# Squares without a break in the setup, and other places for rope, the context squares and two ternary chunks in the attention turns

### Which function is being tuned?

```python
def reference(x, ctx_4096, L0_attn_w_q, ..., L0_xattn_weight, L0_ffn_w_gate, L0_ffn_w_up, L0_ffn_w_down):
    x = _layernorm(x + _L0_attn_ref(x, ...), axis=-1)         # q, k, v = x @ w.T; rope; causal softmax; @ w_out.T
    x = _layernorm(x + _L0_xattn_ref(x, ctx_4096, ...), axis=-1)
    x = _layernorm(x + _L0_ffn_ref(x, ...), axis=-1)
    return x

# _L0_xattn_ref
    sim = jnp.stack([_cosine_sim(embedding, emb_l), _cosine_sim(embedding, embedding), _cosine_sim(embedding, emb_r)], axis=1)
    ...
    out = jnp.einsum('bit,oi->bot', inp_unf * att, w_flat)
# _L0_ffn_ref
    def _weight_quant(w):
        scale = jnp.clip(jnp.mean(jnp.abs(w)), EPS)
        wq = jnp.clip(jnp.round(w / scale), -1.0, 1.0) * scale
        ...
    gate = jax.nn.silu(_bitlinear(x, w_gate))
    up = _bitlinear(x, w_up)
    return _bitlinear(gate * up, w_down)
```

### Which lines change?

In the setup, ScalarE squares all tiles of the first matrix without a break, then makes the high part of item 1's x, then squares the second matrix without a break, and only then begins the high parts of the weights, between which it squares the third matrix. TensorE's sums of squares go to a bank for each matrix and come after other tiles of the projections, and VectorE makes the factors of the second matrix after three tiles of the first matrix's split. In the turns, VectorE takes the maximum of the first half's scores before the first rope; ScalarE squares the context after the second half's exponentials; VectorE sums these squares after the third rope; and of the six ternary chunks the fifth takes the sixth's place between the halves of the output, while the sixth goes to the end of the turn.

```diff
-        NORM = 7
+        NORM = 4
 ...
-                nc.tensor.matmul(ps[:, NORM, KT * m:KT * (m + 1)], ones, wsq[:, m], start=True, stop=True) \
+                nc.tensor.matmul(ps[:, NORM + m, 0:KT], ones, wsq[:, m], start=True, stop=True) \
 ...
-                    if t == (KT - 1, KT - 2, KT - 3)[m]:
+                    if t == (KT - 1, 4, 5)[m]:
                         w_total(m)
 ... (ScalarE, turn)
                 exps(0)
                 if last:
                     conv_high_part(0, 1)
-                act.wait_ge(ctx_loaded, b * 32 + 32)
-
-                act.wait_ge(dots_ready, b)
-                nc.scalar.square(sq[:], ctx9[:]).then_inc(ctx_squared, 1)
                 square_wo(2, 5)
 ...
                 exps(1)
                 square_wo(5, KT)
+                act.wait_ge(ctx_loaded, b * 32 + 32)
+
+                act.wait_ge(dots_ready, b)
+                nc.scalar.square(sq[:], ctx9[:]).then_inc(ctx_squared, 1)
 ... (ScalarE, setup)
             for n in range(KT):
                 square(n)
-                if n == 1:
-                    high_x(1)
+            high_x(1)
+            for n in range(KT, 2 * KT):
+                square(n)
             for n in range(2 * KT):
-                square(n + KT)
                 if n in SPLITS_ACT:
                     high_w(n)
+                if n < KT:
+                    square(n + 2 * KT)
 ... (VectorE, turn)
+                mask_max(0)
                 if has_next:
                     rope(b + 1, 0)
-                mask_max(0)
 ...
                 mask_max(1)
 ...
-                dve.wait_ge(ctx_squared, b + 1)
-                dve.wait_ge(sims_ready, b)
-                nc.vector.reduce_sum(nsq[:], sq[:], AX_X).then_inc(norms_ready, 1)
                 cut_chunk(0)
                 normalise(1)
                 if has_next:
                     rope(b + 1, 2)
+                dve.wait_ge(ctx_squared, b + 1)
+                dve.wait_ge(sims_ready, b)
+                nc.vector.reduce_sum(nsq[:], sq[:], AX_X).then_inc(norms_ready, 1)
                 oT_low_part(0)
 ...
                 cut_chunk(3)
-                cut_chunk(4)
                 if has_next2:
                     x_undo(2)
                     low_x(b + 2)
 ...
                     if c == 0:
-                        cut_chunk(5)
+                        cut_chunk(4)
 ...
                 nc.vector.tensor_scalar(xres, xres, mv[:, 0:1], rstd[:, 1:2], ALU.subtract, ALU.mult) \
                     .then_inc(x1_ready, 1)
+                cut_chunk(5)
 ... (VectorE, setup)
-            split_w(0, range(KT))
+            split_w(0, range(3))
             w_factors(1)
+            split_w(0, range(3, KT))
             first_rope(2)
```

More of the change, by code:

```diff
@@ L1143, in turn @@
                     .then_inc(x1_ready, 1)
+                cut_chunk(5)
             def w_factors(m):
                 dve.wait_ge(w_norm, m + 1)
-                st.wait(st.done(nc.vector.reduce_sum(wnorm[:, m, 0:1], ps[:, NORM, KT * m:KT * (m + 1)], AX_X)))
+                st.wait(st.done(nc.vector.reduce_sum(wnorm[:, m, 0:1], ps[:, NORM + m, 0:KT], AX_X)))
                 nc.vector.tensor_scalar(wnorm[:, m, 0:1], wnorm[:, m, 0:1], 1e-36, None, ALU.max).then_inc(w_norm_sum, 1)
```

### What does the profiler show before the change?

How to read it: one execution, slowest core, us unless ns; L and a number is a source line. 1 busy time by engine, 2 the same in 40 slices (tenths; PEclk the granted TensorE clock), 3 DMA queues, 4 the chain that set the end, 5 groups by cost and what they waited for, 6 DMA issues and landing times.

```text
span 1496.7 us, 23086 instructions
## 1 busy us (share of the span) xinstructions
PE 1385.3 (93%) x7576; PEld 693.7 (46%) x7576; DVE 1123.8 (75%) x1895; ACT 539.1 (36%) x1107; POOL 247.2 (17%) x270
## 2 busy tenths in 40 slices
PE   6787999999999999999999978999999999999996
PEld 2343555555445444444444544444444444444443
DVE  2885564456398788788888847888888888888884
ACT  4764644565423223313313323223223222222221
POOL 1122122212131221321321412000000000000000
PEclk9898999999999999999999988999999999999999
DMA  9413544454434434434334249222222222222200
GB/s 368 196 33 96 195 152 153 133 189 153 153 100 142 159 99 148 152 104 165 130 120 150 78 122 282 71 71 70 81 84 82 76 70 84 70 70 70 70 14 29
DMA packets 63571, 178.92 MB, mean 120 GB/s; under 512 B 15360, under 2 KB 26672, under 8 KB 63536
## 3 DMA queue, kind: packets, MB, share of 16 engines
q1 hardware_dynamic: 63536, 178.48, 36.7%
HBM read 153.02 MB, written 25.43 MB: 119 GB/s over the span
## 4 chain that ended last, share of the span: by engine, by line
issue 48%; PE 21%; DVE 12%; POOL 7%; DMA 5%; ACT 3%; SPq 2%; DVEq 0%; POOLq 0%; ACTq 0%
PE ps L479 18%; DMA ctx<-ctx 5%; DVE below L1019 2%; PE ps L470 2%; POOL simw L1327 2%; PE ps L571 1%; POOL q L1302 1%; DVE weights L999 1%; ACT prob L733 1%; DVE rope_s L856 1%; POOL k L1280 1%; ACT tern L805 1%; PE ps L553 1%; DVE dot L1099 1%; POOL rstd L1297 1%
## 5 line engine op out<-in xcount | busy, mean ns | idle before, releaser
L479 PE MATMUL ps<-weights,xT 128*128 128x512 f16 x2160 | 483.3, 380 | 7.5 <-DVE weights L1118 6.3
L479 PEld LDWEIGHTS ps<-weights,xT 128*128 128x128 f16 x2160 | 208.4, 98 | 251.7 <-issue 7.8
L624 PE MATMUL ps<-weights 128*128 128x512 fp8e4 (+1 forms) x1536 | 300.0, 357 | 0.9 <-issue 0.9
L624 PEld LDWEIGHTS ps<-weights 128*128 128x128 bf16 x1536 | 146.8, 98 | 155.9 <-issue 1.4
L479 PE MATMUL ps<-weights 128*128 128x512 f16 x768 | 172.2, 385 | 7.1 <-issue 5.7
L650 PE MATMUL ps<-weights 128*128 128x512 fp8e4 x704 | 157.4, 380 | 0.0
L825 ACT ACTIVATE weights<-ps,xscale 128x512 f32<-128x512 f32 x96 | 61.7, 643 | 251.4 <-PE ps L624 251.4
L733 ACT ACTIVATE prob<-prob,negmax,undo 128x128 f32<-128x128 f32 x256 | 122.7, 483 | 34.6 <-DVE negmax L1038 34.6
L479 PEld LDWEIGHTS ps<-weights 128*128 128x128 f16 x768 | 75.3, 99 | 101.7 <-issue 13.8
L667 ACT COPY qkT<-ps 128x512 f32<-128x512 f32 x64 | 34.4, 589 | 205.3 <-PE ps L470 205.3
L1297 POOL TENSOR_TENSOR rstd<-rstd,expo 128x1 f32<-128x1 f32 x32 | 17.4, 542 | 536.0 <-DVE rstd L928 536.0
(11 more groups left out here) (142 smaller groups left out, 1811.1 us busy)
## 6 DMA issues: line engine op xcount, KB each, us to landing
wch<-w_ffn SPq DMA_DIRECT2D x96, 688.0 KB, 4.2
wch<-sim_scratch SPq DMA_DIRECT2D x96, 128.0 KB
ternary_scratch<-tern SPq DMA_DIRECT2D x48, 172.0 KB, 1.9
ctx<-ctx SPq DMA_DIRECT2D x16, 512.0 KB
weights<-x SPq DMA_DIRECT2D x16, 512.0 KB, 10.2
x_scratch<-weights SPq DMA_DIRECT2D x16, 512.0 KB, 2.9
weights<-x_scratch SPq DMA_DIRECT2D x16, 512.0 KB, 3.3
out<-k SPq DMA_DIRECT2D x16, 512.0 KB, 2.6
```

The costliest lines, as they stand in the source:

```text
L479: ins = nc.tensor.matmul(ps[:, bank], partsT[:, a, t], weights[:, t, w, half * HALF:(half + 1) * HALF], start=(t == 0 and a + w == 0), sto ...
L624: ins = nc.tensor.matmul(ps[:, 2 * w + a, 0:n], xqT[:, t], w8m[:, t, at:at + n], start=(t == 0), stop=(t == KT - 1))
```

### What were the times without the change?

| what | us |
|---|---|
| time before, median of 3 runs (1495.33 to 1499.22) | 1496.32 |
| the profiled execution's own time | 1498.48 |
| span of its profile | 1496.7 |
| TensorE busy in the span | 1385.3 (93%) |
| VectorE busy | 1123.8 (75%) |
| ScalarE busy | 539.1 (36%) |
| GpSimd busy | 247.2 (17%) |

### What did the forecast say?

TensorE was taken to set the attention's pace, with about 4 us of waits in a 54.55 us cut turn. Cut turns 23 us plus setup 5 gave 28: 1496 less 28 is 1468 us, range 1459 to 1480.

### Faster or slower?

Run time went down by 1.4%.

The changed kernel took 1475.26 us (median of four runs, 1474.19 to 1476.87) beside 1496.12 us before (the median with a fourth run; the three runs above gave 1496.32): 20.9 us less, a ratio of 0.9858 with a 95% interval of 0.9841 to 0.9875.

The account below looks back on a forecast made before the run.

Parts of the forecast that it names:

- The cut turns, 23 us: In the cut turns: each falls from 54.55 to about 51.7 us, 2.8 us less, times 8, gives 23.
- The context's step: In the cut turns: context squares no longer stand before the transposes' copy, nor their sum before VectorE's first chunk; no separate size.
- with the maximum ahead of rope, the probabilities come some 1.3 us earlier: In the turns: taking the maximum before rope brings exponentials and normalised probabilities some 1.3 us earlier, cutting TensorE's wait for them.
- The wait for the bank: In the output product: with the fifth chunk moved, its first half is read before the next projection wants its bank; 6.3 us waits.
- The slower rival named in the prediction: Sixth chunk at the turn's end delays next maximum, x1 store and context load: 1.5 us per cut turn, 1503 us; slower 0.04.
- The setup, 5 us: In the setup: TensorE's sum no longer waits 4.56 us for ScalarE's squares; estimated gain 5 us.
- gain at VectorE's entry into the first turn: At the end of the setup: VectorE enters the first turn an estimated 5 us earlier, counted fully in the total.

### Why was the prediction right in sum, and where its terms were off?

The prediction gave 1468 us (1459 to 1480); the change took 1475.26. The direction and the place were right; 20.9 us came in place of 28. The difference lies in the setup, of whose 5 us some 0.7 were left after turn 0, and in 2.0 us lost behind the turns.

**Main cause.** In the cut turns the context squares on ScalarE waited for a load that could be issued only after the turn before had scaled x1; the issue came 3.5 us behind that scaling, and from the issue to the squares took 10.1 us. Behind the squares stood ScalarE's copy of the transposed probabilities, for which TensorE waited 1.0 us, and their sum on VectorE, for which VectorE waited 1.8 us with the rest of its turn behind it, up to the next x1 scaling. That made a loop, and it set the turn. With the squares and their sum moved back, and nothing else changed, a cut turn fell from 54.64 to 52.58 us and the time by 13.4 us (1484.25 beside 1497.69, ratio 0.9911, 0.9891 to 0.9931). That is most of the measured gain. The rest of the cut turn's fall, to 51.76 us, is the maximum and the chunks together, which gain only behind this move: with the setup's part and this move, adding the maximum gives 52.23 us and adding the chunks 52.84. Whether the squares or their sum held the loop more was not tested.

**The cut turns, 23 us: right in size.** They gave 22.7 us over eight turns (20.6 with turn 14, into which the last of the moved chunks now falls), and the turn that was forecast at 51.7 us measured 51.64 in the trace. A hit that close is partly luck: the prediction put the turn without waits at 50.5 us and guessed the 1.2 us of waits that would be left. The terms behind it were not all right. The prediction took TensorE's waits one by one, as if each could be removed for itself. The context's step held. The step "with the maximum ahead of rope, the probabilities come some 1.3 us earlier" did not: the sixth chunk now stands ahead of the maximum, which begins 3.7 us behind the x1 scaling in place of 2.0, and TensorE still waits 1.4 us a cut turn for them (8.1 us in six turns). Alone, that move changed nothing (ratio 0.9998, 0.9986 to 1.001), because ScalarE then waited longer for the context: 50.7 us over seven turns in place of 42.2. The wait for the bank (0.95 us) did go, but the chunks' move alone made the kernel 14.6 us slower, and the whole change without it could not be told from the whole change (0.9859 and 0.9858 of the time before).

**The slower rival named in the prediction is real, and was disarmed.** It said that the sixth chunk at the end would hold back the DMA queue and the context load, for 1.5 us a turn and 1503 us in all. With the chunks moved alone that happened: the load was issued 8.7 us after the x1 scaling in place of 3.5, a cut turn took 56.51 us, 1.9 more, and the time was 1512.31 us beside 1497.69. In the whole change the load is as late (8.6 us behind the scaling), but the context squares stand behind the second exponentials: from 450 to 800 us ScalarE waits 9.0 us for the load in place of 42.2, and VectorE no longer waits for the squares (12.5 us before, 25.8 with the chunks moved alone).

**The setup, 5 us: the term that failed.** VectorE's first row in turn 0 came at 80.96 us in place of 84.22, 3.3 us earlier, not 5. The prediction let the wait of TensorE's sum (4.56 us) pass straight on to that entry. The sum of squares was indeed ready 2.9 us earlier (26.16 in place of 29.09), but GpSimd takes the root next, and it began that only at 29.48 us, 0.75 earlier than before. The timeline of GpSimd after the change:

```profile
19.62 0.35 POOL L1291 PARTITION_ALL_REDUCE xfit<-xfit  x1 [11.31 <-DVE xfit L874]
29.48 0.59 POOL L1296 TENSOR_TENSOR wnorm<-wnorm,expo 128x1 f32<-128x1 f32 x1 [9.51 <-issue]
```

The 9.51 us before it are put down to no other engine; a like gap follows GpSimd's all-reduce in turn 0 (118.83 us, next row at 126.22), and why is not shown. This row sets the size of the lead: in the four traced kernels with the new setup it begins at 28.79 to 30.75 us, and VectorE enters turn 0 at 80.25 to 82.22, 51.5 us later each time.

And the step "gain at VectorE's entry into the first turn" was carried to the end unpaid: at the end of turn 0 the lead was 0.7 us. The timeline of VectorE there has the new waits:

```profile
104.24 1.35 DVE L1080 TENSOR_REDUCE nsq<-sq 128x9 f32<-128x1152 f32 x1 [2.41 <-ACT sq L769]
107.37 0.69 DVE L1054 TENSOR_TENSOR weights<-ps,weights 128x512 f16<-128x512 f32 x1 [1.78 <-ACT weights L741]
109.42 0.69 DVE L852 SCALAR_TENSOR_TENSOR rope_c<-ps,cosb 128x512 f32<-128x512 f32 x1 [1.36 <-POOL q L1283]
```

In turn 0 ScalarE has three squares of the output weights between the exponentials and the context. With the context's move alone, turn 0 ended 1.7 us later than before. With the setup's part alone, the entry was 2.0 us earlier and the end of turn 0 0.9 in the traced execution, the slowest of ten (1497.33 us); the median of that kernel was 1494.44 us beside 1497.69.

These waits are not the whole account. With the rope put back ahead of the maximum and all else as changed, VectorE has the same three waits (2.40, 1.78 and 1.35 us), enters at 80.92 us and ends turn 0 at 143.49, 2.8 us earlier than before. So between these two traces the maximum's move spends 2.1 us of the lead. Some 0.9 of it goes where a low part of the weights falls beside GpSimd's addition, 2.17 us in place of 1.28; the other 1.2 go in the output product of turn 0, shown here as before, changed, and changed with the rope put back:

```profile
130.89 12.47 PE L479 MATMUL ps<-weights 128*128 128x512 f16 x48 [5.69 <-issue]
129.48 13.16 PE L479 MATMUL ps<-weights 128*128 128x512 f16 x48 [6.81 <-issue]
128.53 12.00 PE L479 MATMUL ps<-weights 128*128 128x512 f16 x48 [6.40 <-issue]
```

The second share may be chance in part: the kernel without the chunks' move, which runs the changed code up to turn 6, took 12.86 us for this product and ended turn 0 at 144.58.

**Given back behind the turns: 2.0 us, which had no term.** Turns 14 and 15 and the second phase together are 1.6 us longer than before (-0.4 and +2.0). VectorE's first weighing in the second phase waits 2.90 us for a load of x1, 1.09 before:

```profile
911.03 1.22 DVE L957 SCALAR_TENSOR_TENSOR weights<-weights,wch 128x1024 f32<-128x1024 f32 x1 [2.90 <-DMA weights<-x_scratch]
```

Its issue stands behind the loads of the ternary weights and of the cosines in the in-order queue, which took 28.7 us from the first of them to it (872.62 to 901.28 us) and 28.0 before, though turn 15 itself had become shorter. No experiment was made for this, and the wait does not carry over one to one: with the context's move alone it is 2.37 us, but the second phase only 0.5 us longer than before. The cause stays open.

### What carries over to other kernels?

TensorE's waits in a steady turn can't be added up as gains: find the loop that closes from turn to turn in the chain of waits (here x1 scaling, DMA queue, context load, squares, their sum, the rest of VectorE's turn), and ask of each part what it takes out of that loop. A move that costs 14.6 us alone and one that is worth nothing alone can both be harmless or useful once the piece that closed the loop has gone, so test parts alone and leave them out one by one. In such a loop, work that waits for a load belongs behind everything on its engine that doesn't need that load, and a lead won in a setup is counted only at the end of the first turn.

### What did the runs show of the hardware?

A VectorE operation of two elements per partition can take 2 us while GpSimd works. After the change the copy of a chunk's two thresholds, which takes 0.17 us in the median, ran beside GpSimd's product of the context once in each of the eight cut turns and took 2.0 us there:

```profile
629.71 2.35 POOL L1313 TENSOR_TENSOR sq<-ctx 128x1024 f32<-128x1024 f32 x1 [9.32 <-DVE nsq L1080]
630.08 2.01 DVE L1017 COPY thr<-thr_all 128x2 f32 x1
```

Both ended within 0.03 us of each other, and the copy stands on the chain that now closes the cut turn. The Trainium skill, "SBUF — State Buffer", section "SBUF: two separate sides", says that the port pair which VectorE and GpSimd share is an exclusive lock that the first holds for its whole instruction, when VectorE's instruction runs in a two-port mode or has two inputs in SBUF; the row agrees, since the copy ended with the product, though no run here shows in which mode the copy ran.

TensorE's clock took back part of turn 0's lead. The output product of turn 0 took 12.47 us at a mean granted clock of 0.84 before, 13.16 us at 0.80 after the change, and 12.00 us at 0.87 with the rope put back ahead of the maximum; the engine had been without work for 5.69, 6.81 and 6.40 us just before it. These figures are means over the levels of 1.2 and 2.4 GHz. A like idle stretch need not cost the same: the third projection of turn 0 ran at 1.00 in 5.34 us before and at 0.71 in 7.48 us with the setup's part alone, in both after about 3 us without work. The Trainium skill, "TensorE: Matmul & The Clock Gate", section "Part 1: The HAM clock gate (the "warmup" mystery)", says that the clock has these two levels and goes by how busy the engine has lately been; the lower clock behind an idle stretch in the output product agrees with it.
